# Rotation of q and k replaced by one factor on q, a straight copy of k, and another order of the stages

## The chip, the cores and the metric

The kernel runs on one core of a Trainium2 chip. The metric is the device time of one execution in microseconds. The kernel before takes 296.25 us in the median of 3 runs (295.87 to 297.29). The profiled execution took 293.11 us; its span, from the first to the last instruction, is 291.1 us. Times below are microseconds unless marked ns.

## The reference

One decoder layer over 16 tiles of 128 tokens with 256 channels. The attention is between the 16 heads of one token (not between tokens): scores are `bshd,bstd->bsht`, so q and k of one score come from the same position and are rotated by the same angle.

```python
q = apply_rope((x @ wq.T).reshape(b, s, H, HD), inv_freq)
k = apply_rope((x @ wk.T).reshape(b, s, H, HD), inv_freq)
v = (x @ wv.T).reshape(b, s, H, HD)
scores = jnp.einsum('bshd,bstd->bsht', q, k) / jnp.sqrt(jnp.float32(HD))
attn = jnp.einsum('bsht,bstd->bshd', jax.nn.softmax(scores, axis=-1), v).reshape(b, s, HIDDEN)
x1 = layernorm(x + attn @ wo.T)
x2 = layernorm(x1 + wkv(time_decay, time_first, x1, ctx))   # running sums over the 128 tokens
h = silu(bitlinear(x2, w1)) * bitlinear(x2, w2)             # ternary weights, 8-bit activations
out = layernorm(x2 + bitlinear(h, w3))
```

`apply_rope` turns each pair (a, b) into (a cos - b sin, a sin + b cos). For one token and one frequency, the product of two pairs turned by the same angle is the product of the pairs times cos^2 + sin^2.

## The kernel before, in words

The work is a software pipeline over 16 tiles, written out by hand. Every engine has its own program: a loop of 21 steps (16 tiles plus `DEPTH` 5), and in each step a list of stages. `on(at(d), stage)` runs a stage for the tile that entered d steps ago, so one engine's step works on up to six tiles. The engines share no clock of steps; they meet only at semaphores. Within an engine the order of the list is the order of execution, and a stage that waits holds up all behind it. VectorE is DVE in the rows, ScalarE is ACT, GpSimd is POOL, TensorE is PE, SyncE (which starts the loads and stores) is SP.

The stations of one tile, with the engine that runs them:

- TensorE projects q and k into `ps_qk` and v into `ps_vt`. VectorE multiplies q and k by the tables of cosines and sines (`rope`, L862), GpSimd subtracts and adds the products into `qk_rot` (`rotate`, L711 and L712), VectorE transposes that by 32 x 32 blocks into `qkD` (`to_dmajor`, L871).
- TensorE makes the scores of 4 tokens by 16 heads at a time (`score`), VectorE takes the maxima of rows (`max_quads` writes `quad_max`, L884, then `max_rows`, `max_hi_part`, `max_lo_part`), TensorE subtracts them (`shift`), ScalarE takes the exponentials (`exp_scores` writes `probs`, L586), TensorE weighs v (`weigh_v`). v itself goes through `copy_v` (writes `v_pad`, L575), `v_to_dmajor` (`vD`), `block_v` and `copy_v_blocks` (`v_blk`, L580).
- VectorE turns the heads back to tokens (`heads_to_tokens`, `recip_sums`, `normalise` write `o_tok`, `o_rec`, `attn`), TensorE and ScalarE turn and project (`turn_attn`, `copy_attn`, `project_out`), VectorE adds the residual and takes mean and variance (`residual`, `moments`, `mean_var` write `res`, `stats`, `mv`), GpSimd takes the inverse deviation (`inv_std`), ScalarE scales (`layernorm`, L643). This happens three times per tile (0, 1, 2 in the names).
- The second part: `turn_k`, `exp_k`, `weigh_past`, `weigh_now`, `scan` on VectorE, then `add_now`, `pair_dens`, `cross_terms`, `recip_den` (`den_rec`), `divide`, `turn_y`.
- The feed-forward part: `amax_of_x`, `floor_x`, `recip_x`, `scale_x` (ScalarE writes `xq`, L609), `turn_xq`, `copy_xq`, `up` in two halves into `ps_a` and `ps_b`, `tanh_gate` and `copy_up` on ScalarE, `gate_up` on VectorE (`gate`, L978), `hidden` on GpSimd (`hid`, L775), `amax_of_h`, `floor_h`, `recip_h`, `scale_of_h` on VectorE (`s_h`, L1001), `scale_h` on ScalarE (`hq`, L654), `turn_hq`, `copy_hq` (two instructions that write `hqT`, L659 and L660), `down`.

The feed-forward weights are made ternary once, in the fill: VectorE sums their absolute values (`weight_sums`, L1020), TensorE adds over partitions, VectorE makes the scales, ScalarE rounds in place (`round_weights`, L649), VectorE cuts (`cut_weights`), GpSimd writes the bf16 weights (`ternary_weights`, L794). A helper `Due` puts each such piece at the first step in which a given tile exists.

Of the kernel before, what the change touches and what calls it, by code (L numbers as in the profile page):

```python
# [20 lines left out]
ALU = mybir.AluOpType  # L21
# [5 lines left out]
P = 128  # L27
# [29 lines left out]
DEPTH = 5  # L57
# [41 lines left out]

def decoder_layer(nc, x_in, xT_in, ctxT_in, wqkv_in, wo_in, w1_in, w2_in, w3_in,  # L100
                  freq_in, decay_in, first_in, ident_in, pads_in, pos_in, out):
    with ExitStack() as ctx:
# [32 lines left out]
        sin_half = sb("sin_half", [P, HH])  # L135
        decay = sb("decay", [P, HALVES])
# [105 lines left out]
        w_cut = sem("w_cut")  # L242
# [4 lines left out]
        rope_products = sem("rope_products")  # L247
        rotated = sem("rotated")
# [76 lines left out]
        def _(sp):  # L325
# [40 lines left out]
            due = Due()  # L366

            def step(at):
                if due("FFN weights", at(1)):
                    load_ffn_weights()  # L370
                on(at(0), load_xT)
                on(at(3), load_ctx)
                on(at(1), load_x)
                on(at(5), store)
# [6 lines left out]
        def _(pe):  # L381
# [27 lines left out]
            def score(k):  # L409
                wait(pe, qk_dmajor, k.t + 1)  # L410
# [77 lines left out]
            def turn_xq(k):  # L488
                wait(pe, x_scaled, k.t + 1)
# [37 lines left out]
            due = Due()  # L527

            def step(at):
                on(at(0), project_qk)  # L530
                on(at(4), up, 1)
                on(at(2), project_out)
                on(at(1), shift)
                on(at(0), project_v)
                on(at(3), turn_y)
                on(at(1), weigh_v, 0)
                on(at(2), turn_k)
                on(at(1), weigh_v, 1)
                on(at(4), turn_hq)
                if due("constants", at(0)):  # L540
                    for ready, count in ((ld_masks, 32), (consts, N_CONST), (dve_consts, 3), (ld_wo, 16)):
                        pe.wait_ge(ready, count)
                on(at(0), score)
                on(at(4), down)
                on(at(3), turn_xq)
                on(at(0), block_v)
                if due("weight sums", at(0)):
                    sum_weights()
                on(at(1), turn_attn)
                if due("ternary weights", at(3)):  # L550
                    pe.wait_ge(ffn_ready, 1)
                on(at(3), up, 0)
# [4 lines left out]
        def _(act):  # L557
# [12 lines left out]
            fn(w_step[:], rate[:], ACT.Exp, scale=-1.0).then_inc(decay_exp, 1)  # L570

# [121 lines left out]
        def _(pool):  # L693
# [105 lines left out]
            def step(at):  # L799
# [4 lines left out]
                if due("weight scales", at(3)):  # L804
                    pool.wait_ge(w_scales, 5)
# [336 lines left out]
```

## Time and profile before

| what | value |
|---|---|
| median of the runs | 296.25 us |
| profiled execution | 293.11 us |
| its span | 291.1 us |
| DVE busy | 228.6 us, 79% |
| PE busy | 223.6 us, 77% |
| POOL busy | 184.7 us, 63% |
| ACT busy | 163.2 us, 56% |
| mean granted clock of TensorE | 0.86 |

The span has three parts: a fill in which the tiles enter and the weights are made ternary, a steady part in which a tile enters and one leaves per step, and a drain. The page draws the span in 40 slices of 7.3 us; a digit is the busy share of a slice in tenths:

```profile
PE   3462996979989898999888989898988785553622
DVE  2686466688999999999999999999999977564221
ACT  2206232446767768485858585767576756544341
POOL 2203116577797979696779778697979777774311
PEclk9859586889999999797999999999999979755555
```

A share over the whole span is a mean over these parts. In a part of its own, a step is as long as the longest closed loop of waits in it, which may lie within one engine's list or run over several engines.

### The profile page before, as it was taken

The page shows a single profiled execution, that of the slowest core. Times are in us where ns is not written, and L with a number is a line of the kernel's source. Part 1 is how long each engine was busy: PE and PEld are TensorE (multiplying, and loading weights), DVE is VectorE, ACT ScalarE, POOL GpSimd, SP SyncE. Part 2 cuts the span into 40 slices and gives each one's busy share as a digit, 9 for nine tenths or more (in the row PEclk, how much of TensorE's full clock was granted, in tenths as well). Part 3 has the DMA queues.
Part 4 walks back from the last instruction along what each step waited for, and adds up shares of the span by engine and source line. Part 5 has one row for each costly group of instructions (what it writes and reads, how often), then busy time and mean ns, then how long its engine had stood idle before and what let it go on. Part 6 is the DMA issues. An engine that isn't in the chain of part 4 may idle for free.

```text
span 291.1 us, 9999 instructions
## 1 busy us (share of the span) xinstructions
PE 223.6 (77%) x3778; PEld 151.4 (52%) x3778; DVE 228.6 (79%) x557; ACT 163.2 (56%) x345; POOL 184.7 (63%) x384
## 2 busy tenths in 40 slices
PE   3462996979989898999888989898988785553622
PEld 1341765656655656667656666666665553321211
DVE  2686466688999999999999999999999977564221
ACT  2206232446767768485858585767576756544341
POOL 2203116577797979696779778697979777774311
PEclk9859586889999999797999999999999979755555
DMA  7900101010020202020202020202011000100000
GB/s 210 334 0 2 38 5 52 24 35 23 2 69 9 74 2 78 2 74 2 74 3 75 3 74 3 74 2 74 25 55 39 21 21 18 37 1 20 0 18 18
DMA packets 11968, 12.34 MB, mean 42 GB/s; under 512 B 1872, under 2 KB 11152, under 8 KB 11920
## 3 DMA queue, kind: packets, MB, share of 16 engines
q1 hardware_dynamic: 11200, 11.67, 12.7%
q8 instruction: 30, 0.49, 0.7%
q14 instruction: 18, 0.15, 0.2%
q10 hardware_dynamic: 720, 0.03, 0.2%
HBM read 9.60 MB, written 2.10 MB: 40 GB/s over the span
## 4 chain that ended last, share of the span: by engine, by line
DVE 25%; PE 24%; issue 20%; POOL 17%; ACT 7%; DMA 3%; SPq 1%; DVEq 0%; POOLq 0%; ACTq 0%
PE ps_s L425 6%; POOL hid L775 5%; PE ps_b L518 5%; DVE quad_max L884 4%; DMA w_raw<-w_in 3%; POOL qk_rot L712 3%; DVE qkD L871 3%; POOL qk_rot L711 3%; DVE gate L978 3%; POOL rstd L766 3%; PE ps_qk L393 3%; DVE qk_cos L862 2%; PE ps_a L505 2%; PE ps_b L505 2%; DVE qk_sin L862 2%
## 5 line engine op out<-in xcount | busy, mean ns | idle before, releaser
L393 PE MATMUL ps_qk<-wqkv,xT 128*128 128x512 f32 x64 | 35.6, 686 | 4.8 <-DMA wqkv<-wqkv_in 4.8
L622 ACT ACTIVATE th<-ps_a,half_gate 128x352 f32<-128x352 f32 x32 | 17.7, 553 | 35.1 <-PE ps_b L505 35.1
L734 POOL TENSOR_TENSOR frac<-state,now 128x512 f32<-128x512 f32 x16 | 20.3, 1268 | 24.2 <-DVE state L948 24.2
L425 PE MATMUL ps_s<-qkD 20*64 20x64 f32 x1024 | 25.2, 242 | 10.8 <-DVE qkD L871 7.5
L775 POOL TENSOR_TENSOR hid<-gate,up_s 128x352 f32<-128x352 f32 x32 | 29.7, 931 | 3.7 <-ACT up_s L627 1.6
L425 PEld LDWEIGHTS ps_s<-qkD 20*64 20x64 f32 x1024 | 20.9, 150 | 16.4 <-DVE qkD L871 7.2
L766 POOL TENSOR_TENSOR rstd<-var_eps,minus_half 128x1 f32<-128x1 f32 x48 | 26.3, 549 | 3.8
L586 ACT ACTIVATE probs<-ps_s 128x512 f32<-128x512 f32 x32 | 18.6, 591 | 16.0 <-PE ps_s L440 16.0
L871 DVE STREAM_TRANSPOSE qkD<-qk_rot 128x512 f32<-128x512 f32 x32 | 20.9, 691 | 6.5 <-POOL qk_rot L712 5.5
L643 ACT ACTIVATE x<-res,nmr,rstd 128x256 f32<-128x256 f32 x32 | 19.3, 603 | 10.5 <-POOL nmr L768 10.5
L978 DVE SCALAR_TENSOR_TENSOR gate<-th,ps_a 128x352 f32<-128x352 f32 x32 | 16.1, 502 | 11.4 <-ACT th L622 11.4
L399 PE MATMUL ps_vt<-wqkv,xT 128*128 128x256 f32 x64 | 19.0, 421 | 5.6 <-ACT v_blk L580 5.6
L458 PE MATMUL ps_o<-probs,v_blk 64*32 64x64 f32 x1024 | 22.2, 227 | 1.0 <-ACT probs L586 0.9
L505 PE MATMUL ps_a<-w,xqT 128*128 128x352 bf16 x64 | 16.7, 347 | 7.6 <-DVE gate L978 4.2
L393 PEld LDWEIGHTS ps_qk<-wqkv,xT 128*128 128x128 f32 x64 | 13.6, 228 | 15.6 <-issue 14.1
L763 POOL TENSOR_TENSOR var_eps<-mv,eps 128x1 f32<-128x1 f32 x48 | 9.2, 191 | 19.6 <-DVE mv L940 19.1
L711 POOL TENSOR_TENSOR qk_rot<-qk_cos,qk_sin 128x256 f32<-128x256 f32 x16 | 11.5, 718 | 15.1 <-DVE qk_sin L862 15.1
L458 PEld LDWEIGHTS ps_o<-probs,v_blk 64*32 64x32 f32 x1024 | 17.1, 112 | 7.3 <-issue 6.9
L935 DVE BATCH_NORM_STATS2 stats<-res 128x6 f32<-128x256 f32 x48 | 20.3, 424 | 0.7
L440 PEld LDWEIGHTS ps_s<-neg_eye,max_hi 128*64 128x64 bf16 x512 | 17.4, 114 | 6.4 <-issue 6.4
L948 DVE TENSOR_TENSOR_SCAN state<-w_tab,past 128x516 f32<-128x516 f32 x16 | 20.5, 1280 | 0.1
L884 DVE TRANSPOSE_TENSOR_REDUCE quad_max<-ps_s 128x32 f32<-128x1024 f32 x16 | 19.8, 1240 | 0.5 <-PE ps_s L425 0.5
(115 smaller groups left out, 629.7 us busy)
## 6 DMA issues: line engine op xcount, KB each, us to landing
xT<-xT_in SPq DMA_DIRECT2D x16, 128.0 KB, 2.4
x_res<-x_in SPq DMA_DIRECT2D x16, 128.0 KB, 2.3
ctxT<-ctxT_in SPq DMA_DIRECT2D x16, 128.0 KB, 2.2
out<-y_out SPq DMA_DIRECT2D x16, 128.0 KB, 1.7
w_raw<-w_in SPq DMA_DIRECT2D x2, 704.0 KB, 7.1
wqkv<-wqkv_in SPq DMA_DIRECT2D x2, 384.0 KB, 4.0
w_raw<-w_in SPq DMA_DIRECT2D x1, 640.0 KB, 8.8
wo<-wo_in SPq DMA_DIRECT2D x1, 256.0 KB, 5.1
```

The costliest lines, as they stand in the source:

```text
L393: last = mm(ps_qk[:], xT[k.slot][:, h, :], wqkv[:, h, 0:2 * C], start=h == 0, stop=h == 1)
L425: last = mm(ps_s[64 * half:64 * half + 64, g % 2, col:col + BLK], kk, q, start=(g < 2 and b < 2), stop=False, skip_group_check=True)
L458: last = mm(ps_o[PAD * g:PAD * g + PAD, dst:dst + BLK], v_blk[k.slot][rows, jj, g, :], probs[rows, g % 2, src:src + BLK], start=True, stop ...
L505: last = mm(bank[:, 0:FH], xqT[:, h, :], w12[:, h, i, cols], start=h == 0, stop=h == 1)
L734: g.tensor_tensor(frac[:].rearrange("p i h n -> p (i h) n"), state[:].rearrange("p i h n -> p (i h) n")[:, :, 0:P], now[:].rearrange("p i ...
L766: g.tensor_tensor(rstd[i][:], var_eps[i][:], minus_half[:], ALU.pow).then_inc(rstd_done[i], 1)
L775: g.tensor_tensor(hid[:, half * FH:(half + 1) * FH], gate[half][:], up_s[half][:], ALU.mult).then_inc(hid_done, 1)
L871: last = v.transpose(qkD[k.slot][:, i].rearrange("p (y h l) -> p h y l", h=HEADS, l=2), by_head[:, i])
L884: v.tensor_reduce(quad_max[:].rearrange("p s c -> p (s c)"), ps_s[:].rearrange("p b (c x) -> p (b c) x", x=PAD), AX.X, ALU.max, apply_tran ...
L935: v.bn_stats(stats[i][:], res[i][:]).then_inc(stats_done[i], 1)
L948: v.tensor_tensor_scan(flat(state), flat(w_tab), flat(past), 0.0, ALU.mult, ALU.add).then_inc(scanned, 1)
L978: v.scalar_tensor_tensor(gate[half][:], th[half][:], 1.0, ps_a[:, 0:FH], ALU.add, ALU.mult).then_inc(gate_done, 1)
```

## The change

Since q and k of a score are turned by the same angle, the new kernel does not turn them. It makes one table `turn_gain` = cos^2 + sin^2, multiplies q by it (`copy_q`, VectorE) and copies k straight (`copy_k`, ScalarE), both into `qk_pad`. The products, the two instructions of `rotate` and their buffers are gone. The pipeline is one step deeper (`DEPTH` 6, 22 steps), all five step lists are in another order, loads of xT are asked for one step earlier, and the pieces of the weight preparation stand one by one in the lists, one or two steps later than before (`once` runs a piece when tile 0 is at the given depth).

```diff
-DEPTH = 5
+DEPTH = 6
...
+def once(tile, stage, *which):
+
+    if tile is not None and tile.t == 0:
+        stage(*which)
...
+                    wait(sp, qk_projected, k.t - 1)
                     wait(sp, v_projected, k.t - 1)
...
-                wait(pe, rope_products, k.t)
+                wait(pe, k_copied, k.t)
...
+            def copy_k(k):
+                wait(act, q_copied, k.t + 1)
+                wait(act, qk_dmajor, k.t)
+                fn(qk_pad[:, 1, :, 0:HD], ps_qk[:, C:2 * C].rearrange("p (h d) -> p h d", d=HD), ACT.Copy
+                   ).then_inc(k_copied, 1)
...
-            def rotate(k):
-                wait(pool, rope_products, k.t + 1)
-                wait(pool, qk_dmajor, k.t)
-                g.tensor_tensor(qk_rot[:, :, 0:HH], qk_cos[:, :, 0, :], qk_sin[:, :, 1, :], ALU.subtract)
-                g.tensor_tensor(qk_rot[:, :, HH:HD], qk_sin[:, :, 0, :], qk_cos[:, :, 1, :],
-                                ALU.add).then_inc(rotated, 1)
...
+            v.tensor_tensor(sin_sq[:], sin_t[:], sin_t[:], ALU.mult).then_inc(rope_ready, 1)
+            dve.wait_ge(rope_ready, 3)
+            v.tensor_tensor(turn_gain[:], cos_t[:], cos_t[:], ALU.mult).then_inc(rope_ready, 1)
+            dve.wait_ge(rope_ready, 4)
+            v.tensor_tensor(turn_gain[:], turn_gain[:], sin_sq[:], ALU.add).then_inc(rope_ready, 1)
...
+            def copy_q(k):
...
                 wait(dve, qk_projected, k.t + 1)
-                wait(dve, rotated, k.t)
-                src = ps_qk[:].rearrange("p (g i) -> p g i", i=HH)
-                for dst, tab in ((qk_cos, cos_t), (qk_sin, sin_t)):
-                    last = v.tensor_tensor(dst[:].rearrange("p a b i -> p (a b) i"), src,
-                                           tab[:].unsqueeze(1).broadcast_to([P, groups, HH]), ALU.mult)
-                last.then_inc(rope_products, 1)
+                wait(dve, qk_dmajor, k.t)
+                v.tensor_tensor(qk_pad[:, 0, :, 0:HD].rearrange("p h (a i) -> p h a i", i=HH),
+                                ps_qk[:, 0:C].rearrange("p (h a i) -> p h a i", a=2, i=HH),
+                                turn_gain[:].unsqueeze(1).unsqueeze(1).broadcast_to([P, HEADS, 2, HH]),
+                                ALU.mult).then_inc(q_copied, 1)
...
             def to_dmajor(k):
-                wait(dve, rotated, k.t + 1)
+                wait(dve, q_copied, k.t + 1)
+                wait(dve, k_copied, k.t + 1)
                 wait(dve, scores, k.t - 1)
...
+                once(at(3), round_weights)
...
+                once(at(4), ternary_weights)
...
+                once(at(2), weight_sums)
```

In the new lists GpSimd's `ternary_weights` (step of tile 0 at depth 4) stands before `inv_std` 1, ScalarE's `round_weights` (depth 3) before `layernorm` 0, VectorE's `weight_sums` (depth 2) before `residual` 0 and `copy_q`, its three `cut_weights` (depth 3) between the stages.

The first place is ScalarE's list in a steady step, from `scale_h` (`hq`) to the next `scale_x` (`xq`). Before:

```order
L654 ACTIVATE hq<-hid,magic,s_h 128x704
L602 ACTIVATE past<-ps_w,u_past 128x128 x2
L602 ACTIVATE now<-ps_w,u_now 128x128 x2
L643 ACTIVATE x_0<-res,nmr,rstd 128x256
L659 ACTIVATE hqT<-ps_a,neg_magic 128x512
L660 ACTIVATE hqT<-ps_b,neg_magic 128x256
L609 ACTIVATE xq<-x_0,magic,s_x 128x256
```

The same stretch now; `qk_pad` is `copy_k`, the first stage of ScalarE's next step:

```order
L655 ACTIVATE hq<-hid,magic,s_h 128x704
L644 ACTIVATE x_0<-res,nmr,rstd 128x256
L581 ACTIVATE v_blk<-ps_vt 128x512
L587 ACTIVATE probs<-ps_s 128x512 x2
L660 ACTIVATE hqT<-ps_a,neg_magic 128x512
L661 ACTIVATE hqT<-ps_b,neg_magic 128x256
L570 ACTIVATE qk_pad<-ps_qk 128x16x16
L610 ACTIVATE xq<-x_0,magic,s_x 128x256
```

`v_blk` and the two `probs` have moved in between `hq` and `hqT`, the exponentials of `exp_k` out of it, and `copy_k` stands behind `hqT`.

The second place is VectorE's list from the second `gate_up` (`gate`) to `to_dmajor` (`qkD`). Before, with `rope` ahead of it:

```order
L862 TENSOR_TENSOR qk_cos<-ps_qk,cos_t 128x512
L862 TENSOR_TENSOR qk_sin<-ps_qk,sin_t 128x512
L978 SCALAR_TENSOR_TENSOR gate<-th,ps_a 128x352
L923 TENSOR_TENSOR res<-ps_o,x_res 128x256
L935 BN_STATS stats<-res 128x6
L940 BN_AGGR mv<-stats 128x2
L984 TENSOR_REDUCE amax_h<-hid 128x1
```

Now, from `scale_of_h` (`s_h`) to `to_dmajor`; `qk_pad` is `copy_q`:

```order
L996 TENSOR_SCALAR s_h<-rec_h,s_h 128x1
L916 TENSOR_TENSOR res<-ps_o,x_res 128x256
L854 TENSOR_TENSOR qk_pad<-ps_qk,turn_gain 128x16x16
L928 BN_STATS stats<-res 128x6
L1003 TENSOR_SCALAR s_out<-c_h,k_down 128x1
L954 TENSOR_REDUCE amax_x<-x_0 128x1
L943 SCALAR_TENSOR_TENSOR state<-w_tab,past 128x516
L962 TENSOR_SCALAR c_x<-amax_x 128x1
L933 BN_AGGR mv<-stats 128x2
L967 RECIPROCAL s_x<-c_x 128x1
L864 STREAM_TRANSPOSE qkD<-qk_pad 128x16x16x2 x2
```

The two products between the gates are gone; the residual, `copy_q` and the scan now stand together between `s_h` and `qkD`.

## Rows read from the trace of the kernel before

**Rows 1.** Stretch, length; busy PE, PEld, DVE, ACT, POOL; clock, DMA share, GB/s.

```profile
119.33:134.00 14.67, 13.82 (x238) 10.21 (x237) 13.57 (x34) 9.73 (x21) 11.64 (x24) 0.85 0.12 38
189.64:203.32 13.68, 12.42 (x238) 8.45 (x236) 13.28 (x34) 9.68 (x22) 11.15 (x24) 1.00 0.15 41
```

**Rows 2.** Timeline of VectorE, one steady step: start, duration, line, tiles.

```profile
189.64 1.24 DVE L884 TRANSPOSE_TENSOR_REDUCE quad_max<-ps_s 128x32 f32<-128x1024 f32 x1
...
191.01 0.42 DVE L935 BATCH_NORM_STATS2 stats<-res 128x6 f32<-128x256 f32 x1
191.35 0.48 DVE L896 CAST max_hi<-row_max 128x16 bf16<-128x16 f32 x1
...
192.24 0.94 DVE L954 RECIPROCAL den_rec<-den_pair 128x128 f32<-128x128 f32 x1
...
193.13 0.67 DVE L862 TENSOR_TENSOR qk_cos<-ps_qk,cos_t 128x512 f32<-128x512 f32 x1
...
194.32 0.50 DVE L978 SCALAR_TENSOR_TENSOR gate<-th,ps_a 128x352 f32<-128x352 f32 x1
...
195.92 0.89 DVE L984 TENSOR_REDUCE amax_h<-hid 128x1 f32<-128x704 f32 x1
...
197.51 0.20 DVE L1001 TENSOR_SCALAR s_h<-rec_h,s_h 128x1 f32<-128x1 f32 x1
...
198.49 1.30 DVE L871 STREAM_TRANSPOSE qkD<-qk_rot 128x512 f32<-128x512 f32 x2
199.72 0.67 DVE L905 STREAM_TRANSPOSE o_tok<-ps_o 128x512 f32<-128x512 f32 x1
...
200.62 0.70 DVE L878 STREAM_TRANSPOSE vD<-v_pad 128x512 f32<-128x512 f32 x1
...
202.61 0.40 DVE L915 TENSOR_TENSOR attn<-o_tok,o_rec 128x256 f32<-128x256 f32 x1
202.93 0.48 DVE L930 SCALAR_TENSOR_TENSOR res<-ps_b,s_out,x 128x256 f32<-128x256 f32 x1
```

**Rows 3.** The fill, timelines: VectorE, ScalarE (three rows), GpSimd; brackets: idle time, releaser.

```profile
13.85 4.81 DVE L1020 TENSOR_REDUCE wsum<-w_raw 128x1 f32<-128x1408 f32 x3 [0.47 <-DMA w_raw<-w_in]
...
24.21 4.57 ACT L649 ACTIVATE w_raw<-w_raw,magic,wrec 128x1408 f32<-128x1408 f32 x3 [14.27 <-DVE k_gate L1035]
...
29.17 1.06 ACT L586 ACTIVATE probs<-ps_s 128x512 f32<-128x512 f32 x2
...
62.10 0.60 ACT L609 ACTIVATE xq<-x,magic,s_x 128x256 f32<-128x256 f32 x1 [1.36 <-DVE s_x L972]
...
42.34 1.47 POOL L794 TENSOR_SCALAR w<-w_raw 128x1536 bf16<-128x1536 f32 x1 [11.99 <-DVE w_raw L1026]
```

**Rows 4.** Timeline of ScalarE where feed-forward tile 12 begins.

```profile
228.95 0.60 ACT L609 ACTIVATE xq<-x,magic,s_x 128x256 f32<-128x256 f32 x1 [0.41 <-DVE s_x L972]
```

**Rows 5.** Timeline of ScalarE, the same step.

```profile
194.68 0.60 ACT L586 ACTIVATE probs<-ps_s 128x512 f32<-128x512 f32 x1 [0.59 <-PE ps_s L440]
...
196.24 0.38 ACT L575 ACTIVATE v_pad<-ps_vt 128x256 f32<-128x256 f32 x1
...
197.75 0.97 ACT L654 ACTIVATE hq<-hid,magic,s_h 128x704 f32<-128x704 f32 x1
...
199.63 0.60 ACT L643 ACTIVATE x<-res,nmr,rstd 128x256 f32<-128x256 f32 x1
200.14 0.68 ACT L659 ACTIVATE hqT<-ps_a,neg_magic 128x512 bf16<-128x512 f32 x1
200.71 0.47 ACT L660 ACTIVATE hqT<-ps_b,neg_magic 128x256 bf16<-128x256 f32 x1
```

**Rows 6.** Timeline of GpSimd, the same step.

```profile
191.29 0.51 POOL L749 TENSOR_TENSOR cross<-frac 128x128 f32<-128x128 f32 x1
...
194.00 1.89 POOL L775 TENSOR_TENSOR hid<-gate,up_s 128x352 f32<-128x352 f32 x2
```

**Rows 7.** All 16 casts of max_hi: shortest, median, longest, in ns.

```profile
L896 DVE CAST max_hi<-row_max x16: 157/476/483, 20.6 to 232.4; 128x16 bf16<-128x16 f32 x16
```

More of the change, by code:

```diff
@@ L241, in decoder_layer @@
         w_rounded = sem("w_rounded")
-        w_cut = sem("w_cut")
+        w_cut = [sem(f"w_cut{i}") for i in range(3)]
         ffn_ready = sem("ffn_ready")
@@ L400, in project_v, with constants @@
                 last.then_inc(v_projected, 1)
+            def constants():
+                for ready, count in ((ld_masks, 32), (consts, N_CONST), (dve_consts, 3), (ld_wo, 16)):
+                    pe.wait_ge(ready, count)
             def block_v(k):
+                if k.t == 0:
+                    constants()
                 wait(pe, v_dmajor, k.t + 1)
@@ L525, in sum_weights @@
                 mm(ps_a[:, 0:3], ones[:], wsum[:], start=True, stop=True).then_inc(w_total, 1)
-            due = Due()
             def step(at):
+                on(at(2), shift)
+                once(at(3), sum_weights)
+                on(at(6), turn_hq)
+                on(at(1), project_v)
+                on(at(2), weigh_v, 0)
+                on(at(6), down)
+                on(at(5), turn_xq)
+                on(at(2), weigh_v, 1)
+                on(at(5), up, 0)
+                on(at(1), score)
+                on(at(5), up, 1)
+                on(at(4), turn_y)
                 on(at(0), project_qk)
-                on(at(4), up, 1)
+                on(at(2), turn_attn)
+                on(at(3), turn_k)
+                on(at(1), block_v)
                 on(at(2), project_out)
[L533 to L552, printed above, removed]
             run_steps(step)
@@ L810, in step @@
                 on(at(3), add_now)
[L811 to L812 removed]
+                on(at(3), pair_dens)
                 on(at(4), ffn_scales)
[L814 removed]
                 on(at(3), cross_terms)
+                on(at(2), inv_std, 0)
+                on(at(3), divide)
                 on(at(5), inv_std, 2)
@@ new lines, in step @@
+                on(at(3), mean_var, 0)
+                on(at(5), recip_x)
+                on(at(1), to_dmajor)
+                on(at(6), residual, 2)
+                on(at(4), recip_den)
+                on(at(6), moments, 2)
+                on(at(2), heads_to_tokens)
+                once(at(3), cut_weights, 0)
+                on(at(6), mean_var, 2)
+                on(at(2), recip_sums)
+                on(at(5), gate_up, 0)
+                on(at(1), v_to_dmajor)
+                on(at(2), normalise)
@@ new lines, in step @@
+                on(at(1), max_quads)
+                on(at(5), gate_up, 1)
+                on(at(4), residual, 1)
+                once(at(3), cut_weights, 1)
+                on(at(4), moments, 1)
+                on(at(1), max_rows)
+                on(at(5), amax_of_h)
+                on(at(1), max_hi_part)
+                on(at(4), mean_var, 1)
+                on(at(5), floor_h)
+                once(at(3), cut_weights, 2)
+                once(at(1), wkv_tables)
+                on(at(1), max_lo_part)
@@ L1082, in _ @@
+                on(at(5), recip_h)
+                on(at(5), scale_of_h)
+                once(at(2), weight_sums)
+                on(at(2), residual, 0)
+                on(at(0), copy_q)
+                on(at(2), moments, 0)
+                on(at(5), scale_of_out)
+                once(at(2), weight_scales)
+                on(at(4), amax_of_x)
+                on(at(3), scan)
+                on(at(4), floor_x)
             run_steps(step)
```

138 lines of the change are left out of this document (43 added, 95 removed).

## The prediction

> **What bounds the kernel now.** I read the page first (its slices show VectorE at 9 tenths without a break from about 73 us to 233 us, TensorE at 8 to 9, the others lower), then the busy times of single stretches, then the timelines of VectorE, ScalarE and GpSimd over one step of the steady part, and last the starts of the first and the last feed-forward tile. One steady step lasts 13.68 us; VectorE is busy for 13.28 of it, TensorE for 12.42, GpSimd for 11.15, ScalarE for 9.68, at a granted clock of 1.00 [rows 1]. VectorE's instructions stand shoulder to shoulder: the two transposes of q and k begin at 198.49 and take 1.30, and the next instruction begins at 199.72, 0.07 before they end [rows 2]. So VectorE is the bound of the steady part before, and about 0.07 of each of its durations lies beside the next one.
>
> The feed-forward stage sets the frame of the whole run, because its two PSUM banks, `hid` and `hq32` hold one tile at a time: tile 0 enters it (scale_x, the write of `xq`) at 62.10 [rows 3], tile 12 at 228.95 [rows 4], which is 12 passes of 13.90, and from there to the end of the 291.1 us span are 62.15 us. Against 12 x 13.68 the passes lose 2.7 us in all to slower steps; one of them lasts 14.67 at a granted clock of 0.85 [rows 1].
>
> **The change, part by part.** On VectorE the two products of the rotation go (they begin at 193.13, and the next instruction begins at 194.32: 1.19 us per tile), and copy_q comes. It is half as wide, reads PSUM and one small table, and is nearest to `attn` (0.40) and `res` (0.48) [rows 2], so 0.33 to 0.41 after the overlap; I take 0.35. VectorE loses 0.84 us of work per tile. GpSimd loses its two rotation instructions and had slack anyway. ScalarE gets copy_k, nearest to the write of `v_pad`, 0.38 [rows 5]. The three tiny additions for the factor run once, while q and k of tile 0 are still being projected: nothing. The second projection wait of the loads of xT costs nothing either, since they are asked for a step earlier.
>
> If VectorE stayed the bound, a step would fall to about 12.8. I do not expect that, because of a wait that the new order makes. ScalarE now runs, per step, hq (scale_h), ln1, v_blk, the two probs, the two hqT, and then, first in its next step, copy_k; and VectorE's to_dmajor waits for copy_k. scale_h in its turn waits for VectorE's scale_of_h of the same step. This closes a loop, and I add it up from the durations in [rows 2, 5, 6].
>
> VectorE from to_dmajor to the second gate instruction: qkD 1.30, res 0.48, den_rec 0.94, stats 0.42, o_tok 0.67, gate 0.50, vD 0.70, attn 0.40, quad_max 1.24 [rows 2] make 6.65; less nine overlaps of 0.07, 6.02. The stats value goes with the 0.34 between its start (191.01) and the next one (191.35), so the overlap holds there. Two short ones (mv, o_rec) at 0.13 each, the 0.20 of s_h less an overlap, give 6.28. Then gate 0.50; hid on GpSimd, half of 1.89 for two, 0.94 [rows 6]; two semaphore hops of 0.05: 7.82. From amax_h (195.92) to the end of s_h (197.71) are 1.79 [rows 2]; without the residual that sat inside, and with max_hi and a short mv under the tail of amax_h, about 1.6: 9.42.
>
> ScalarE after it: hq 0.97, x 0.60, v_blk and two probs at 0.60 each (same shape), hqT 0.68 and 0.47, copy_k 0.38 make 4.90; seven overlaps of 0.09 (x begins at 199.63, the next at 200.14, 0.09 before its end) leave 4.27 [rows 5]. Two hops of 0.05 close the loop: 9.42 + 0.05 + 4.27 + 0.05 = 13.79. Each of the hops and roundings may be 0.03 off, so 13.6 to 14.0; I take 13.75.
>
> What VectorE does between scale_of_h and to_dmajor (residual0, copy_q, stats, s_out, amax_x, the scan, c_x) lies beside ScalarE's 4.27. VectorE's whole step is now 13.68 - 0.84 = 12.84, so in a loop of 13.75 it idles for 0.9 us, waiting for copy_k. copy_q sits exactly in that stretch, and the rotation that left is not on the loop. So nearly nothing of the 0.84 arrives in the steady part: 12 passes at 13.75 are 165.0, with the same 2.7 of slower steps 167.7, against 166.85: **+0.8 us**.
>
> Fill. Before, the weight pieces stand in a row ahead of tile 0: VectorE begins the sums at 13.85 and needs 4.81 for them before it may touch tile 0's maxima, ScalarE rounds from 24.21 for 4.57, and tile 0's probs begin only at 29.17 [rows 3]. In the new order sums, cuts and rounding come one to two steps later, so that only quad_max, a small remainder, q and k of tile 1, the v turn and the shift stand before tile 0's probs: about 19 (the sums' start at 13.85, by which the scores are done, the 1.24 of quad_max and some 4 for TensorE's part, an estimate), a lead of 10 us. It is given back in part. The sums now stand before residual0 of tile 0 on VectorE (4.8); the three ternary writes on GpSimd (1.47 for one [rows 3], so 4.2) now stand before inv_std1 of tile 0, on which ln1, amax_x and FFN entry hang. Gone from their old place are the last ternary write, 1.47, and its cut, somewhat shorter: about 2.4. The rounding lies beside q and k of tile 3 and I cost it at nothing; if that cover is missing, 4.6. This gives 10 - 4.8 - 4.2 + 2.4 = 3.4 earlier: FFN entry of tile 0 at about 58.8: **-3.3 us**. Ends: 8 earlier if the ternary writes are hidden, 1 later if the rounding is not.
>
> Drain. Depth 6 instead of 5 moves the feed-forward stage one step further from the scores, so more of it runs alone. The passes stay serial as before; in the first of them quad_max and its followers (1.24 and some 0.4 [rows 2]) are already over; I take half of that: **-0.8 us**, between -2 and +1.5, the upper end if TensorE, with less to do, falls to the lower level earlier.
>
> Sum: +0.8 - 3.3 - 0.8 = -3.3 us on the profiled execution, 293.1 us (its span 291.1 and 2.0 around it): 289.8. The median of the runs is 296.25, 3.1 above the profiled one; the same change put on it gives **293.0 us**.
>
> A rule on max_hi is one of the rivals. The rows: this cast of 16 values takes 0.157 at least and 0.476 in the median [rows 7]. In the steady step it begins at 191.35, while GpSimd's cross runs from 191.29, and ends at 191.83, just behind the end of cross at 191.80 [rows 2, 6]. In the new order it falls, by the sum above, into GpSimd's wait for mv of ln1, and I count it at the short value; a loop of 13.75 is with that, one of 14.05 with the long value.
>
> The Trainium skill, "SBUF — State Buffer", section "Who interferes with whom", says that a cast can enter a two-port mode and that whichever of it and a GpSimd instruction starts first keeps the shared port pair to its end. By that rule, the trace agrees at 191.35 (0.48), and every VectorE instruction of this kind that meets a GpSimd one in the new order would pay again.
>
> **The rivals.**
> 1. VectorE stays the bound and the loop has slack that I do not see: 12.84 per step, 12 x (12.84 - 13.75) = -10.9, so 282. For it: VectorE's unbroken rows [rows 2]. Against it: ScalarE's order is fixed, and its eight instructions cannot run before scale_of_h. Chance 0.12.
> 2. max_hi, or c_h and s_h beside it, meet a GpSimd instruction again: 0.476 - 0.157 = 0.3 per step on the loop, 12 x 0.3 = 3.6: 296.6. For: 0.476 is the median [rows 7]. Against: hid ends about 1 us before. Chance 0.15.
> 3. Slower: the granted clock. In the new order TensorE waits in one piece (about 0.9, an estimate by the same sums) before the second half of up for the gate, and q and k projection, turn_attn and turn_k behind it lead through exp_k to the same scale_h, so TensorE is a second loop of nearly the same length. A step at 0.85 costs 14.67 - 13.68 = 1.0 [rows 1]. The 2.7 already counted are about three such steps. From 5 more on the run is slower than before; with seven more 300. Against: TensorE's work per step is the same 12.42. Chance 0.16.
> 4. The fill gives all its lead back (rounding or ternary writes wholly on the path): FFN entry at 62 to 63: 296.8. Chance 0.12.
>
> That the rotation stays is no rival: the order shows its instructions gone.
>
> **How the numbers follow.** My forecast has 0.45, with its own range of 290 to 296. What a measurement of this kernel can tell from no change is about 0.5%, 1.5 us. Faster: 0.42 of the forecast, all of rival 1, 0.02 each of rivals 2 and 4: 0.58. Same: 0.03 of the forecast, 0.10 and 0.08 of rivals 2 and 4, 0.01 of rival 3: 0.22. Slower: the rest, 0.20. The range for 8 in 10 goes from 287.5, leaving out rival 1, to 298.5, leaving out the longer half of rival 3.
>
> **What would show it.** In the new profile VectorE waits about 0.9 us per step before `qkD`, and the wait is ended by ScalarE's `qk_pad`; ScalarE shows hq to `qk_pad` without a gap; quad_max repeats every 13.7 to 13.9; max_hi takes about 0.16; the first `xq` begins between 56 and 61. I am wrong if quad_max repeats in under 13.4 (then the loop is shorter than its rows), if another wait ends last before `qkD`, or if the first `xq` is not before 62.

## The result and the profile after

The new kernel takes 283.9 us in the median of four runs (282.07 to 287.67), the kernel before 296.06 beside it; the ratio is 0.957 with a 95% interval of 0.950 to 0.964. In a second comparison it is 0.961 (0.954 to 0.968). It is faster, as forecast, but by about 12 us instead of 3.3, and 283.9 lies below the range given.

The profiled execution shown here is the longest of the four, 287.67 us with a span of 285.4 and a mean granted clock of 0.83; a second one of the same kernel, called the second trace below (run a2), has a span of 279.5 and a clock of 0.88. Their steady steps are alike. Some executions of a kernel take over 1.5% more than its fastest, at a lower granted clock, 287.67 among them, and the ratios leave these out.

Busy time in three stretches of the trace after: the first and second pass of the feed-forward stage, and a steady step. The columns are the stretch, its length, then TensorE, its weight loads, VectorE, ScalarE and GpSimd busy (with counts), and the granted clock.

```profile
57.62:72.95 15.33, 14.13 (x231) 9.46 (x232) 11.80 (x29) 8.91 (x22) 9.60 (x19) 0.78 0.10 28
72.95:87.28 14.33, 13.52 (x237) 9.20 (x238) 11.93 (x32) 9.47 (x23) 9.90 (x22) 0.88 0.13 39
155.25:168.80 13.55, 12.28 (x237) 8.38 (x238) 11.94 (x32) 9.70 (x24) 9.81 (x22) 1.00 0.14 42
```

A step lasts 13.54 where it lasted 13.68 [rows 1], and VectorE is now busy for 11.94 of it instead of 13.28. At a granted clock of 1.00 (the level of 2.4 GHz) TensorE needs 12.28 per step; in the first pass, at 0.78, it is busy for 14.13 of 15.33.

VectorE after, one steady step (start, duration, line, tiles; in brackets the idle time before it and what ended it):

```profile
155.48 1.30 DVE L864 STREAM_TRANSPOSE qkD<-qk_pad 128x512 f32<-128x512 f32 x2 [0.88 <-ACT qk_pad L570]
...
160.41 1.24 DVE L877 TRANSPOSE_TENSOR_REDUCE quad_max<-ps_s 128x32 f32<-128x1024 f32 x1
161.58 0.48 DVE L973 SCALAR_TENSOR_TENSOR gate<-th,ps_a 128x352 f32<-128x352 f32 x1
...
163.16 0.89 DVE L979 TENSOR_REDUCE amax_h<-hid 128x1 f32<-128x704 f32 x1 [0.22 <-POOL hid L767]
...
164.55 0.21 DVE L996 TENSOR_SCALAR s_h<-rec_h,s_h 128x1 f32<-128x1 f32 x1
...
165.01 0.41 DVE L854 TENSOR_TENSOR qk_pad<-ps_qk,turn_gain 128x256 f32<-128x256 f32 x1
...
166.30 0.42 DVE L954 TENSOR_REDUCE amax_x<-x 128x1 f32<-128x256 f32 x1 [0.43 <-ACT x L644]
...
169.02 1.31 DVE L864 STREAM_TRANSPOSE qkD<-qk_pad 128x512 f32<-128x512 f32 x2 [0.88 <-ACT qk_pad L570]
```

ScalarE in the same step:

```profile
164.80 0.97 ACT L655 ACTIVATE hq<-hid,magic,s_h 128x704 f32<-128x704 f32 x1 [0.67 <-DVE s_h L996]
165.68 0.59 ACT L644 ACTIVATE x<-res,nmr,rstd 128x256 f32<-128x256 f32 x1
166.17 0.57 ACT L581 ACTIVATE v_blk<-ps_vt 128x512 f32<-128x512 f32 x1
166.65 1.07 ACT L587 ACTIVATE probs<-ps_s 128x512 f32<-128x512 f32 x2
167.60 0.69 ACT L660 ACTIVATE hqT<-ps_a,neg_magic 128x512 bf16<-128x512 f32 x1
168.18 0.48 ACT L661 ACTIVATE hqT<-ps_b,neg_magic 128x256 bf16<-128x256 f32 x1
168.53 0.40 ACT L570 ACTIVATE qk_pad<-ps_qk 128x256 f32<-128x256 f32 x1
```

The loop that the prediction added up is there: `hq` waits 0.67 for `s_h`, ScalarE runs without a gap to `qk_pad`, and VectorE waits 0.88 for that before `qkD`. All 16 casts of `max_hi`, shortest, median and longest in ns, answer [rows 7]:

```profile
L889 DVE CAST max_hi<-row_max x16: 164/165/544, 14.4 to 218.9; 128x16 bf16<-128x16 f32 x16
```

The fill after, rows of ScalarE and GpSimd, and the entry of tile 12 into the feed-forward stage (answering [rows 3, 4]):

```profile
17.52 1.10 ACT L587 ACTIVATE probs<-ps_s 128x512 f32<-128x512 f32 x2
47.95 4.31 POOL L788 TENSOR_SCALAR w<-w_raw 128x1408 bf16<-128x1408 f32 x3
57.62 0.60 ACT L610 ACTIVATE xq<-x,magic,s_x 128x256 f32<-128x256 f32 x1 [0.86 <-DVE s_x L967]
223.71 0.59 ACT L610 ACTIVATE xq<-x,magic,s_x 128x256 f32<-128x256 f32 x1
```

Tile 0 has its `probs` at 17.52 (29.17 before) and enters the feed-forward stage at 57.62 (62.10 before).

### The profile page after: what moved, and what is told of

The parts are those of the page before. It is cut to its first block, busy times and chain, and to the rows that moved or that the text cites. A ratio compares the mean times of both kernels' runs of the same rounds, so it can differ in the third digit from the quotient of the medians.

```text
span 285.4 us, 9992 instructions
## 1 busy us (share of the span) xinstructions
PE 226.7 (79%) x3778; PEld 150.5 (53%) x3778; DVE 209.0 (73%) x544; ACT 164.2 (58%) x361; POOL 163.4 (57%) x352
## 4 chain that ended last, share of the span: by engine, by line
issue 30%; PE 26%; DVE 20%; ACT 15%; POOL 5%; DMA 1%; DVEq 1%; ACTq 0%; POOLq 0%; SPq 0%
PE ps_qk L384 8%; POOL hid L767 4%; DVE qkD L864 3%; DVE o_tok L898 3%; PE ps_a L508 3%; DVE quad_max L877 2%; PE ps_b L508 2%; ACT probs L587 2%; PE ps_a L376 2%; ACT hqT L660 2%; PE ps_s L424 2%; ACT v_blk L581 2%; DVE stats L928 2%; PE ps_b L521 2%; DVE res L923 2%
## 5 line engine op out<-in xcount | busy, mean ns | idle before, releaser
L384 PE MATMUL ps_qk<-wqkv,xT 128*128 128x512 f32 x64 | 41.2, 780 | 4.9 <-DMA wqkv<-wqkv_in 4.9
L726 POOL TENSOR_TENSOR frac<-state,now 128x512 f32<-128x512 f32 x16 | 18.9, 1179 | 21.2 <-DVE state L943 21.2
L864 DVE STREAM_TRANSPOSE qkD<-qk_pad 128x512 f32<-128x512 f32 x32 | 20.8, 689 | 12.6 <-ACT qk_pad L570 12.6
L424 PE MATMUL ps_s<-qkD 20*64 20x64 f32 x1024 | 23.6, 232 | 4.7 <-PE ps_s L424 3.2
L508 PE MATMUL ps_a<-w,xqT 128*128 128x352 bf16 x64 | 17.7, 364 | 11.4 <-DVE gate L973 5.3
L424 PEld LDWEIGHTS ps_s<-qkD 20*64 20x64 f32 x1024 | 19.5, 140 | 10.9 <-issue 5.4
L376 PE MATMUL ps_a<-ident,hq 128*128 128x128 f32 x64 | 12.3, 323 | 13.7 <-ACT hq L655 13.7
L655 ACT ACTIVATE hq<-hid,magic,s_h 128x704 f32<-128x704 f32 x16 | 15.7, 978 | 10.9 <-DVE s_h L996 10.9
L521 PE MATMUL ps_b<-w,hqT 128*128 128x256 bf16 x96 | 15.8, 310 | 7.2 <-ACT hqT L661 7.2
L439 PE MATMUL ps_s<-neg_eye,max_hi 128*64 128x64 bf16 x512 | 18.9, 198 | 1.6 <-DVE max_lo L893 1.6
```

The costliest lines, as they stand in the source:

```text
L384: last = mm(ps_qk[:], xT[k.slot][:, h, :], wqkv[:, h, 0:2 * C], start=h == 0, stop=h == 1)
L424: last = mm(ps_s[64 * half:64 * half + 64, g % 2, col:col + BLK], kk, q, start=(g < 2 and b < 2), stop=False, skip_group_check=True)
L439: last = mm(o, m, neg_eye[:, half, :], start=False, stop=part is max_lo, skip_group_check=True)
L508: last = mm(bank[:, 0:FH], xqT[:, h, :], w12[:, h, i, cols], start=h == 0, stop=h == 1)
L521: last = mm(ps_b[:, 0:C], hqT[:, c, :], w3[:, c, :], start=c == 0, stop=c == FCH - 1)
L864: last = v.transpose(qkD[k.slot][:, i].rearrange("p (y h l) -> p h y l", h=HEADS, l=2), qk_pad[:, i])
```

## The experiments

Every kernel was compared with the kernel before on the same chip. Step is the distance of two `quad_max` at full clock; first pass is that of the first two `xq`. Each edited kernel has one trace, and the two traces of one kernel differ by 1.3 (before) and 1.8 (new) in the first `xq`.

| kernel | edit | step | first `xq` | first pass | ratio to before (95%) |
|---|---|---|---|---|---|
| before, two traces | | 13.68 | 62.10, 63.43 | 14.26, 14.74 | 1 |
| new, two traces | whole change | 13.54 | 57.62, 55.85 | 15.33, 13.84 | 0.957, 0.961 |
| r1 | old order, rotation gone | 13.60 | 59.55 | 14.88 | 0.990 (0.982 to 0.998) |
| o1 | new order, rotation kept | 14.02 | 62.08 | 16.91 | 1.012 (1.006 to 1.017) |
| aw | new, weight pieces where they were | 13.54 | 61.34 | 15.33 | 0.980 (0.974 to 0.986) |
| f1 | new, weight sums a step earlier | 13.54 | 54.03 | 13.39 | 0.953 (0.948 to 0.959) |
| f2 | new, ternary writes a step earlier | 13.54 | 57.61 | 13.39 | 0.961 (0.955 to 0.967) |
| d1 | new, 0.6 us more on VectorE | 13.54 | 58.01 | 15.06 | 0.969 (0.965 to 0.972) |
| d2 | new, two more GpSimd operations | 13.78 | 52.85 | 15.25 | none formed; 281.44 to 287.91 against 295.49 |
| c1 | new, copy_k earlier on ScalarE | 13.25 | 58.73 | 16.69 | 0.959 (0.948 to 0.969) |
| cf1 | c1 and sums a step earlier | 13.25 | 54.48 | 16.68 | 0.947 (0.942 to 0.952) |

**Both kernels traced a second time (b2, the kernel before; a2, the new one).** No edit.

> The kernel before once more, for a second trace of it. Theory A (the 8 us by which my forecast of the median missed lie in steps at a lower granted clock, of which the first trace of before had few and its timed runs more): span 292 to 296, with more than the three steps over 14 us that the first trace has, all of them at a granted clock under 0.95; the steps at 1.00 stay at 13.68. Rival B (the missing time is in the steady step itself): the steps at 1.00 differ from 13.68 by over 0.1.

> The changed kernel once more, for a second trace of it beside timed runs. Theory A: the steps at a granted clock of 1.00 are again 13.54 long with 0.88 of VectorE idle before qkD, and the run is 279 to 285 by how many steps run below 1.00; first xq at 55 to 58. Rival B: some steps at 1.00 are well under 13.5.

b2 took 295.05 us with a span of 293.2: first `xq` at 63.43, 165.86 to the thirteenth (tile 12), 63.9 from there to the end. a2 took 281.73 (its median 282.66): 55.85, 162.72 and 60.9, which make its span of 279.5. Beside b2 the new kernel gains 7.6 in the fill, 3.1 in the passes and 3.0 in the drain. The extra time of b2 over the first trace of before is in fill and drain, not in slow steady steps, so neither theory of b2 holds; Theory A of a2 does.

**r1: the rotation alone.** The old order; `copy_q` stands in `rope`'s place, `rotate` is gone, `copy_k` stands ahead of the first half of `exp_scores`.

```diff
 # ScalarE
+                on(at(0), copy_k)
 # GpSimd
-                on(at(1), rotate)
 # VectorE
-                on(at(0), rope)
+                on(at(0), copy_q)
```

> The kernel before with the one factor on q and the straight copy of k alone (copy_q in the place of the two products, copy_k on ScalarE before the first probs, GpSimd's rotation gone), in the old order of the stages and of the weight pieces. Theory V (VectorE was the bound of the steady step before): the step falls by nearly the 0.84 that VectorE loses, to 12.9 to 13.1, and the run to 286 to 289. Rival O (the gain of the change comes from the new order; the old order has other waits just under 13.7): the step stays over 13.4 and the run over 292.

The step falls by 0.08 only, though VectorE is busy for 12.57 of it instead of 13.28. VectorE of r1, the two waits of the step:

```profile
176.31 0.52 DVE L982 SCALAR_TENSOR_TENSOR gate<-th,ps_a 128x352 f32<-128x352 f32 x1 [0.23 <-ACT th L628]
...
178.39 0.89 DVE L988 TENSOR_REDUCE amax_h<-hid 128x1 f32<-128x704 f32 x1 [0.55 <-POOL hid L775]
```

What is taken from VectorE comes back as 0.23 and 0.55 of waiting for the feed-forward chain (`th`, `gate`, `hid`, `amax_h`). So in the old order VectorE was not the only bound: in r1 a second one stands 0.08 behind it. Rival O's step holds, and its run of over 292 is just missed (291.82).

**o1: the new order alone.** `rope` in `copy_q`'s place, `rotate` on GpSimd behind `weigh_now`, no `copy_k`.

```diff
 # ScalarE
-                on(at(1), copy_k)
 # GpSimd
                 on(at(3), weigh_now)
+                on(at(0), rotate)
 # VectorE
-                on(at(0), copy_q)
+                on(at(0), rope)
```

> The new order with the old rotation: rope stands on VectorE where copy_q stood, rotate on GpSimd between weigh_now and add_now, and copy_k is gone from ScalarE. Theory O (the order gives the steady gain; the rotation's two VectorE products fall into the 0.87 us in which VectorE waits before qkD): steps of 13.1 to 13.6, run 281 to 286. Theory J (order and rotation only work together, because with 0.84 us more VectorE is full again): steps of 13.7 or more, run 289 or more.

The step is 14.02 and the run 298.86: Theory O falls, and the new order alone is 1.2% slower than the kernel before. VectorE and GpSimd of o1 in a step:

```profile
176.12 1.25 DVE L948 TENSOR_TENSOR_SCAN state<-w_tab,past 128x516 f32<-128x516 f32 x1
...
177.91 1.31 DVE L869 STREAM_TRANSPOSE qkD<-qk_rot 128x512 f32<-128x512 f32 x2 [0.30 <-POOL qk_rot L706]
...
182.59 0.51 DVE L913 TENSOR_TENSOR attn<-o_tok,o_rec 128x256 f32<-128x256 f32 x1
```

```profile
175.55 0.73 POOL L705 TENSOR_TENSOR qk_rot<-qk_cos,qk_sin 128x256 f32<-128x256 f32 x1
176.24 1.64 POOL L706 TENSOR_TENSOR qk_rot<-qk_sin,qk_cos 128x256 f32<-128x256 f32 x1
```

The stretch between `s_h` and `qkD` is not shorter without `copy_k`, since `rope` and `rotate` now fill it, and the second GpSimd instruction takes 1.64 beside VectorE's scan, where it takes 0.72 or 0.73 in all 16 steps of the kernel before. `qkD` waits for it. By pieces of the loop, o1 against the new kernel: from the start of `s_h` to `qkD` 4.58 and 4.47; from there to the second `gate` 6.28 and 6.10 (`attn` takes 0.51 while GpSimd's `yT` runs, and 0.38 in the new kernel); from `gate` to `amax_h`, which waits for GpSimd's `hid`, 1.77 and 1.58. So the new order pays only without the rotation.

**d1 and d2: which part of the rotation the new order cannot carry.** d1 adds one VectorE product of 128x512 ahead of `copy_q`, d2 two GpSimd subtractions behind `weigh_now`; nothing reads their results.

```diff
 # d1, in copy_q
+                v.tensor_tensor(extra[:], ps_qk[:].rearrange("p (g i) -> p g i", i=HH),
+                                cos_t[:].unsqueeze(1).broadcast_to([P, 4 * HEADS, HH]), ALU.mult)
 # d2, GpSimd
                 on(at(3), weigh_now)
+                on(at(0), extra_turn)
```

> The new kernel with one more VectorE product of 128x512 from PSUM (written to a buffer that nothing reads) ahead of copy_q, about 0.6 us per step. Theory L (the forecast's: VectorE waits 0.87 before qkD for a chain that runs over ScalarE, so what is added in that stretch costs nothing): step 13.53 to 13.60, the wait before qkD about 0.3, run 281 to 284. Theory V (what VectorE gets, the step pays, as the o1 step of 14.02 suggests): step 14.0 or more, run 288 or more.

> The new kernel with two GpSimd subtractions of 128x256 (on constants, results unused) where o1 had the two of its rotation, 1.4 us per step; nothing on VectorE waits for them directly. Theory L: GpSimd has 1.17 of waiting there, so frac and what hangs on it come 0.3 to 1.2 later off the loop, step 13.53 to 13.60. Theory S (GpSimd beside VectorE's scan is what made o1 slow: its second subtraction took 1.64 there instead of 0.73, and the feed-forward scales behind frac come later): step 13.8 to 14.0, run 286 or more.

VectorE of d1, and GpSimd of d2:

```profile
154.57 1.30 DVE L867 STREAM_TRANSPOSE qkD<-qk_pad 128x512 f32<-128x512 f32 x2 [0.85 <-ACT qk_pad L571]
```

```profile
162.32 1.54 POOL L727 TENSOR_TENSOR extra<-cos_t 128x256 f32<-128x256 f32 x1
```

VectorE of d2, one step on:

```profile
172.49 0.89 DVE L990 TENSOR_REDUCE amax_h<-hid 128x1 f32<-128x704 f32 x1 [0.41 <-POOL hid L777]
```

In d1 the 0.6 us (the added product takes 0.68) cost nothing in the step (13.54), so what VectorE does in that stretch is beside the loop, as the prediction said; the wait before `qkD` even stays (0.85), because the added product takes the place of the 0.43 that VectorE waited before `amax_x` in the new kernel, and VectorE's instructions behind it run closer. The whole run is nevertheless about 1% longer than the new kernel's (0.969 against 0.957 and 0.961), 285.95 where Theory L has 281 to 284. Where, its trace does not settle: the second `xq` comes at 73.07, against 72.95 and 69.69 in the two traces of the new kernel. In d2 the step is 13.78, between the two theories' steps, and the 286 of Theory S is not reached, since this trace enters the feed-forward stage earliest. The first operation takes 1.54 beside the scan, all behind it on GpSimd comes later, `hid` too, and `gate` to `amax_h` takes 1.76 (170.73 to 172.49) instead of 1.58. So of o1's 0.48 over the new kernel's step, 0.24 can be had from GpSimd alone, most of it at `hid`; the rest is the wait of `qkD` for `rotate` and the longer `attn`.

**aw: the weight pieces in their old places.**

```diff
 # VectorE
+                once(at(1), weight_sums)
                 on(at(1), max_quads)
...
                 on(at(1), max_lo_part)
+                once(at(1), weight_scales)
 # ScalarE
+                once(at(1), round_weights)
                 on(at(1), copy_v_blocks)
 # GpSimd
+                once(at(2), ternary_weights)
                 on(at(2), inv_std, 0)
```

The cuts and TensorE's share of the sums move with them, and the calls at the new places are gone.

> The new kernel with the weight pieces put back to where they stood before (sums, rounding and scales ahead of tile 0's softmax, cuts and ternary writes of tile 0's second step). Steady steps should stay 13.53. Theory W (the fill's gain is the pieces' new places): first xq at 61 or later instead of 55.85 to 57.62, run 287 or more. Theory C (the fill's gain is the new order and TensorE's clock in it, the pieces matter little): first xq before 59, run under 285.

The first `xq` comes at 61.34 and the ratio goes from 0.957 to 0.980; Theory W's threshold of 287 is passed (289.25). So the new places of the pieces are worth 3.7 to 5.5 us at the first `xq` (against its two traces), and by the ratios about 6 us of the run (0.019 to 0.023 of 296).

Read in a row, three kernels divide the whole change. The rotation alone gives 0.990 (r1); with the new order and its sixth step of depth, the pieces still in their old places, it is 0.980 (aw; the two intervals overlap); with the new places it is 0.957 and 0.961. That is about 3, 3 and 6 us. The shorter steady step is 12 x 0.14 = 1.7 of these 12. No run has the new order at the old depth.

**f1 and f2: the two prices in the fill, one by one.**

```diff
 # f1, VectorE
-                once(at(2), weight_sums)
+                once(at(1), weight_sums)
 # f2, GpSimd
-                once(at(4), ternary_weights)
                 on(at(4), inv_std, 1)
+                once(at(3), ternary_weights)
                 on(at(3), weigh_past)
```

> The new kernel with the weight sums (4.80 us on VectorE, just ahead of tile 0's residual) one step earlier, where VectorE waits for TensorE and ScalarE from 15.2 to 20.1. Theory F (as the forecast had it: the sums lie wholly on the path of tile 0): first xq 4.1 earlier, 51.8 against 55.85. Theory P (only the 3.0 after project_out's end lie on it, and q and k of tile 1 are 0.7 later): first xq about 53.5. Steps 13.53. Run by F 278.5, by P 280.5.

> The new kernel with the three ternary writes (4.30 us on GpSimd, just ahead of tile 0's second inv_std) one step earlier, where GpSimd waits from 32.8 to 40.8. Theory F (as the forecast had it: wholly on the path): first xq 4.2 earlier, at 51.7. Theory P (2.2 of them lie beside VectorE's maxima, residual and statistics, whose mv comes at 50.65 at the earliest): first xq about 53.7. max_lo of that step 0.17 instead of 1.39. Steps 13.53. Run by F 278.5, by P 280.5.

f1 enters at 54.03, near Theory P's 53.5 and 1.8 to 3.6 earlier than the new kernel's two traces. But its projection of q and k at 34 is a quick one:

```profile
34.27 1.98 PE L384 MATMUL ps_qk<-wqkv,xT 128*128 128x512 f32 x4
```

The new kernel's two traces have 3.72 and 3.78 for it (below), and d2, whose pieces stand as in the new kernel, enters at 52.85, earlier than f1. So what the sums cost on the path is not settled by this one trace. f2 enters at 57.61, no earlier than the new kernel: the times of both theories are missed. VectorE of f2, then GpSimd of f2, then TensorE of f2:

```profile
35.24 1.07 DVE L908 TENSOR_TENSOR attn<-o_tok,o_rec 128x256 f32<-128x256 f32 x1
...
38.38 1.35 DVE L889 CAST max_hi<-row_max 128x16 bf16<-128x16 f32 x1
...
54.79 0.42 DVE L916 TENSOR_TENSOR res<-ps_o,x_res 128x256 f32<-128x256 f32 x1 [3.05 <-PE ps_o L471]
```

```profile
38.34 1.37 POOL L788 TENSOR_SCALAR w<-w_raw 128x1408 bf16<-128x1408 f32 x1 [2.29 <-DVE w_raw L1022]
```

```profile
49.55 3.32 PE L384 MATMUL ps_qk<-wqkv,xT 128*128 128x512 f32 x4
```

The writes, of which the first runs from 34.68 to 36.05, now stretch `attn` (0.38 in a steady step) and `max_hi` (0.17 there) and hold up `past`, which begins at 42.10 behind the third of them, and one step later VectorE waits 3.05 for TensorE, whose projection of q and k takes 3.32. The same projection in the second trace of the new kernel:

```profile
35.35 3.72 PE L384 MATMUL ps_qk<-wqkv,xT 128*128 128x512 f32 x4
48.06 1.88 PE L384 MATMUL ps_qk<-wqkv,xT 128*128 128x512 f32 x4
```

and in its first trace, the slower one:

```profile
35.00 3.78 PE L384 MATMUL ps_qk<-wqkv,xT 128*128 128x512 f32 x4
48.52 3.62 PE L384 MATMUL ps_qk<-wqkv,xT 128*128 128x512 f32 x4
```

The two durations of four matmuls are those of the two clock levels: the granted clock is 1.00 (2.4 GHz) during the 1.88 and 0.50 (1.2 GHz) during the 3.62. The projection at 48 differs by 1.74 between the two traces of one kernel, and the first `xq` by 1.77; the granted clock from 37 to 55 us is 0.95 in the second and 0.73 in the first.

What this projection does to the writes stands in the same two traces. VectorE of the first:

```profile
54.79 0.42 DVE L916 TENSOR_TENSOR res<-ps_o,x_res 128x256 f32<-128x256 f32 x1 [2.51 <-PE ps_o L471]
```

The residual begins at 54.79 as in f2, behind TensorE again, though here the writes stand in their new place and are done at 52.26. So beside a slow projection the writes do not come last, moved or not. VectorE and GpSimd of the second trace:

```profile
50.51 0.17 DVE L933 BATCH_NORM_AGGREGATE mv<-stats 128x2 f32<-128x6 f32 x1
```

```profile
51.98 0.18 POOL L755 TENSOR_TENSOR var_eps<-mv,eps 128x1 f32<-128x1 f32 x1
```

Here the projection is quick and the writes do come last: `mv` is ready at 50.68, and the inverse deviation that the entry hangs on begins at 51.98, right behind them. So 1.3 of their 4.3 stand directly on the path there.

**c1 and cf1: off the loop.** In c1 `copy_k` runs one step earlier, ahead of `v_blk`; cf1 adds f1's edit (the sums behind `copy_q` of tile 1).

```diff
 # ScalarE
-                on(at(1), copy_k)
...
                 on(at(4), layernorm, 1)
+                on(at(0), copy_k)
                 on(at(1), copy_v_blocks)
```

> The changed kernel with one line moved: ScalarE copies k of the tile that VectorE has just done (between ln1 and v_blk, in the same step as copy_q) instead of first thing in the next step, so that VectorE's transposes no longer wait for v_blk, the probs and hqT of ScalarE. Theory L (the steady step of 13.54 is the loop over ScalarE's hq to copy_k): the idle time of 0.88 before qkD goes, a step takes 12.8 to 13.1, and 12 steps give 5 to 8 us: 276 to 279. Rival P (the feed-forward pass over TensorE, or TensorE's own 12.3, holds the step, and the wait for copy_k only shows it): the step stays within 0.15 of 13.54 and VectorE waits at another place; 282 to 284.

> The new kernel with copy_k one step earlier in ScalarE's row (ahead of v_blk instead of behind hqT) and the weight sums one step earlier (behind copy_q of tile 1). If the two effects add (step 13.24 as in c1, first xq at about 55): 12 x 13.24 + 55 + 61 + 2 = 277, faster than the new kernel by 1.5 to 2.5%. If a slow first pass comes with the shorter step, as in c1 (16.69): 280.

VectorE of c1 begins `qkD` without a wait, and the step is 13.25, 0.29 shorter. VectorE and TensorE of c1:

```profile
167.66 1.31 DVE L864 STREAM_TRANSPOSE qkD<-qk_pad 128x512 f32<-128x512 f32 x2
169.50 0.48 DVE L923 SCALAR_TENSOR_TENSOR res<-ps_b,s_out,x 128x256 f32<-128x256 f32 x1 [0.53 <-issue]
```

```profile
168.56 0.83 PE L521 MATMUL ps_b<-w,hqT 128*128 128x256 bf16 x6 [0.20 <-ACT hqT L661]
```

The step lies between those of the two theories. VectorE now waits 0.53 right behind `qkD`, before the residual whose `ps_b` TensorE has made from `hqT` at 169.39. So ScalarE's row from `hq` still sets the step, by way of `hqT` instead of `copy_k`, as far as one trace shows.

The 12 x 0.29 = 3.5 that the step should give do not arrive: c1's ratio is 0.959, beside 0.961 of the new kernel on the same chip. Busy time of cf1 in its first pass:

```profile
54.48:71.16 16.68, 16.13 (x262) 10.48 (x254) 13.03 (x31) 8.90 (x21) 9.45 (x19) 0.69 0.09 26
```

The first pass lasts 16.68 at a granted clock of 0.69, TensorE busy for 16.13 of it. In f1 it lasts 13.39:

```profile
54.03:67.42 13.39, 11.62 (x231) 7.86 (x232) 11.69 (x29) 9.10 (x21) 9.56 (x19) 1.00 0.12 32
```

So a first pass mostly at the lower level takes back 3.3 in both c1 and cf1; whether their edit brings that level about stays open. cf1 has the lowest ratio measured here, 0.947, and 281.1 us in the median of six runs (277.76 to 282.17), where 277 or 280 was expected; beside f1, 281.13 and 0.953, the difference is not settled.

## Why the prediction was right in kind and wrong in size

**The loop was right, its length was not.** VectorE waits 0.88 before `qkD` (forecast 0.9), ScalarE's `qk_pad` ends the wait, `max_hi` takes 0.165 in the median (rival 2 is out; o1 has 0.165 too and r1 0.476, so the order does it), d1 shows that VectorE's work there is free and c1 that moving `copy_k` off the loop shortens it. But the step is 13.54, not 13.75. By pieces, forecast and measured from the rows above: `qkD` to the second `gate` 6.28 and 6.10 (155.48 to 161.58); from there to `amax_h` 1.54 and 1.58; to the end of `s_h` 1.60 and 1.60; `hq` to the end of `qk_pad` 4.27 and 4.13; hops 0.10 and 0.13. The two that are off are the long sums of back-to-back instructions. About half of the 0.32 is overlap, 0.08 and 0.11 instead of the 0.07 and 0.09 that I took from one pair each; the other half is instructions that are 0.02 to 0.05 shorter than in the trace before. On 12 passes 0.21 is 2.5 us, and it turned the term from a gain into a loss. That the wait came out as forecast is partly luck: 0.9 was to be all of VectorE's idle time in a step, and the rows have 0.43 before `amax_x` and 0.22 before `amax_h` beside the 0.88.

**"The same 2.7 of slower steps" failed.** What the 12 passes lose beyond 12 full-clock steps is 3.6 in the first trace after, but 0.2 in the second and nothing in f2 (162.32 for 12 steps of 13.54). In the first trace 2.6 of the 3.6 lie in the first two passes, at granted clocks of 0.78 and 0.88, and 0.7 in a later pass of 14.26. This loss differs from trace to trace of one kernel, and I carried it over as fixed.

**The fill term failed in both directions.** Forecast -3.3, it measures -4.5 to -7.6, by which traces are paired. The lead at `probs` was forecast as 10 and is 11.7 (29.17 to 17.52; 10.6 in the second trace). I then charged all 4.8 of the sums and all 4.2 of the ternary writes to the path (three at 1.47 would be 4.4; they measure 4.3). Of the writes 1.3 stand directly on it in the second trace after, and in the first TensorE comes last; what the sums cost stays open. And I left out a term: in the fill the rotation was a hand-over through three engines. The projection and `qkD` of tile 0 in the trace before, and then in the second trace after:

```profile
4.83 3.74 PE L393 MATMUL ps_qk<-wqkv,xT 128*128 128x512 f32 x4 [4.83 <-DMA wqkv<-wqkv_in]
11.48 1.30 DVE L871 STREAM_TRANSPOSE qkD<-qk_rot 128x512 f32<-128x512 f32 x2 [1.58 <-POOL qk_rot L712]
```

```profile
4.75 3.64 PE L384 MATMUL ps_qk<-wqkv,xT 128*128 128x512 f32 x4 [4.75 <-DMA wqkv<-wqkv_in]
9.53 1.31 DVE L864 STREAM_TRANSPOSE qkD<-qk_pad 128x512 f32<-128x512 f32 x2 [0.60 <-ACT qk_pad L570]
```

From the end of the projection to `qkD` that is 2.91 and 1.14, so 1.77 for this hand-over; I priced the rotation by VectorE's 0.84 alone, and GpSimd's part as slack. r1, which has this edit and nothing else, enters the feed-forward stage 2.6 to 3.9 earlier than the kernel before; which hand-overs of the fill are on the path was not shown tile by tile. The effects don't add, though: o1 and aw enter at 62.08 and 61.34. How much of the fill's gain is the clock of its projections and how much the places stays open, since kernels with nearly the same fill enter anywhere from 52.85 (d2) to 58.01 (d1).

**The profiled execution came near by chance; the change itself was too small.** On the profiled execution the forecast was 289.8, and the first one after is 287.67, 2.1 off. But 293.11 is the least of its kernel's runs beside it and 287.67 the most of its own, so the 5.4 between them are not the change. The medians (296.06 and 283.9) differ by 12.2 and the quickest runs (293.11 and 281.73) by 11.4. So putting the change on the median was sound, and the -3.3 was short by 8 to 9 us. Fill, passes and drain, forecast -3.3, +0.8 and -0.8, are -7.6, -3.1 and -3.0 between b2 and a2, and -6.3, -4.1 and -1.2 between the first trace before and a2. The steps that failed are thus the fill term, and in the passes the loop's length and the 2.7 carried over. The drain lies outside its bounds of -2 to +1.5 by the one pair and inside by the other; what its sixth step of depth does was not separated.

**VectorE as the bound of the old steady part.** Half right: r1 shows a second chain 0.08 behind it, at least with `copy_k` on ScalarE. That VectorE's 0.84 would not arrive was right, but the reason holds in the old order as well as in the new one.

**The rivals.** Rival 1 (12.84 per step) names nearly the right time, 282, for the wrong reason: VectorE is busy for 11.94 and waits. Rival 3's clock is real, but it falls mostly in some runs' fill and first passes, not on five more steady steps. Rival 4 did not happen.

## What to carry to other kernels

A part of a change must be priced on the chain that the whole change leaves: taking the rotation out is worth 1% in the old order (r1, 0.990), and in the new one 5% (o1, 1.012, to the new kernel, 0.957 and 0.961). In a fill, price a removed operation by the hand-over that it takes out of one tile's chain (1.77 here), not by the time of its busiest engine (0.84). And look at where a trace stands among the runs of its kernel before two traces are compared: the first ones of the two kernels differ by 5.4 us, the medians by 12.2.

## What was not expected of the hardware

A GpSimd addition of 128x256 took 0.72 or 0.73 in the kernel before and 1.64 when it began 0.12 behind VectorE's scan of 1.25 (o1), and the cast `max_hi` took 1.35 instead of 0.17 when it began 0.04 behind a GpSimd write of 1.37 (f2). So in these rows either engine holds up the other, and the one that begins second pays. The Trainium skill, "SBUF — State Buffer", section "Who interferes with whom", says that a cast can enter a two-port mode, and that then whoever issues first keeps the shared port pair for its whole instruction and the other one is blocked; by that rule, the trace of f2 agrees (the cast ends at 39.73, the write at 39.71).

The fill and the first pass are where the two traces of the new kernel differ most: 57.62 and 55.85 for the first `xq`, 15.33 and 13.84 for the first pass, with granted clocks of 0.78 and 0.88 in that pass. Their steps at a granted clock of 1.00 are equal to 0.01.
